# Edge scores of a graph attention layer: attention vector held in PSUM, made columns scaled and compared out of PSUM, late columns taken one gather at a time

## What was changed

The pieces of a group are reordered: columns 0 and 1, then 3 and 4 (the made ones of the late groups), then column 2. The attention vector is copied once into the free half of the PSUM bank that now holds only column 2, and the product reads it there. In the late groups the made columns are no longer copied to SBUF and then put through the leaky maximum with the others: VectorE scales them by 0.2 out of PSUM into SBUF and compares the result with PSUM. The leaky maximum covers the three fetched columns. Column 2's gather has a semaphore of its own, waited for later. The one-hot columns that VectorE writes between these steps are spread one by one, and the last now stands ahead of the product. PSUM's last piece is released after the product.

```diff
--- before.py
+++ after.py
@@ -55,11 +55,11 @@
 BEHIND = 4
 
 
-PIECES = [(0, 1), (2,), (3, 4)]
+PIECES = [(0, 1), (3, 4), (2,)]
 NP = len(PIECES)
-FETCHED = [j for piece in PIECES[:-1] for j in piece]
+MADE = PIECES[1]
+FETCHED = [j for piece in PIECES if piece != MADE for j in piece]
 FETCH_AFTER = (0, 2, 3)
-MADE = PIECES[-1]
 COUNTED = [(0, 1), (2,), (3, 4)]
 ROWS = (G + len(MADE)) * P
 MIX_BANKS = T
@@ -871,30 +871,59 @@
 
                 v.tensor_copy(idx_ring[:, b % 4, :, :], edge_ids[:, :, bass.ds(g * G, G)]).then_inc(sem("indices"), 1)
 
+            att_rows = banks[T + NP - 1][0:P, D:2 * D]
+
+            def row_sums(r):
+
+                return banks[T + r][0:P, 0:len(PIECES[r]) * D]
+
+            def part_of(rows, r):
+                return rows[:, PIECES[r][0] * D:(PIECES[r][-1] + 1) * D]
+
+            def leaky(rows, columns):
+
+                at = slice(columns[0] * D, (columns[-1] + 1) * D)
+                z = rows[:, at]
+                return v.scalar_tensor_tensor(scored_rows[:, at], z, 0.2, z, ALU.mult, ALU.max)
+
+            def weigh(rows):
+
+                cells = rows.rearrange("p (g c) -> p g c", g=G)
+                return v.tensor_tensor(cells, cells, att_rows.unsqueeze(1).to_broadcast([P, G, D]), ALU.mult)
+
+            def head_sums(s, rows):
+                return v.tensor_reduce(sc_ring[:, s, :, :].rearrange("p g h -> p (g h)"),
+                                       rows.rearrange("p (a c) -> p a c", c=HD), AX.X, ALU.add)
+
+            scored_rows = tc[:, :, :].rearrange("p t d -> p (t d)")
+
             def add_rows(g, *pieces):
 
                 s = g % 2
                 dve.wait_ge(sem(f"gathered{s}"), (g // 2 + 1) * (G * 16))
                 for r in pieces:
-                    columns = PIECES[r]
                     dve.wait_ge(sem("z_made"), g * NP + (r + 1))
-                    piece = gat[:, s, 0, columns[0] * D:(columns[-1] + 1) * D]
-                    v.tensor_tensor(piece, piece, banks[T + r][0:P, 0:len(columns) * D], ALU.add)\
-                        .then_inc(sem("z_read"), 1)
+                    if g == 0 and r == NP - 1:
+                        early.note(v.tensor_copy(att_rows, Vt(0, "att")))
+                    piece = part_of(gat[:, s, 0, :], r)
+                    ins = v.tensor_tensor(piece, piece, row_sums(r), ALU.add)
+                    if r < NP - 1:
+                        ins.then_inc(sem("z_read"), 1)
+                    else:
+                        early.note(ins)
 
             def score_rows(g):
 
                 s = g % 2
-                zl, zr = gat[:, s, 0, :], tc[:, :, :].rearrange("p t d -> p (t d)")
+                dve.wait_ge(sem("z_read"), g * NP + NP - 1)
+                early.fence()
+                early.link(leaky(gat[:, s, 0, :], range(G)))
+                weigh(scored_rows).then_inc(sem("z_read"), 1)
                 dve.wait_ge(sem("z_read"), (g + 1) * NP)
-                early.link(v.scalar_tensor_tensor(zr, zl, 0.2, zl, ALU.mult, ALU.max))
-                early.link(v.tensor_tensor(zl.rearrange("p (g c) -> p g c", g=G), zr.rearrange("p (g c) -> p g c", g=G),
-                                           Vt(0, "att").unsqueeze(1).to_broadcast([P, G, D]), ALU.mult))
                 if g >= 2:
                     for w in range(2):
                         after(dve, sem(f"scattered{w}"), scores_written(w, g - 1, 0, g - 1))
-                v.tensor_reduce(sc_ring[:, s, :, :].rearrange("p g h -> p (g h)"),
-                                zl.rearrange("p (a c) -> p a c", c=HD), AX.X, ALU.add).then_inc(sem("scored"), 1)
+                head_sums(s, scored_rows).then_inc(sem("scored"), 1)
                 copy_indices(g + 2, g + 2)
 
             early = Chain(dve, sem("edge_own"))
@@ -939,34 +968,48 @@
             def late_group(g, b, ch, segment):
 
                 s = b % 2
-                rows = len(FETCHED)
-                zl = gat[:, s, 0, :]
-                zr = tc[:, :, :].rearrange("p t d -> p (t d)")
-                dve.wait_ge(sem(f"late{s}"), g * (8 * rows) + (16 * rows - 8 * rows * (LATE + s)))
-                for r, columns in enumerate(PIECES[:-1]):
-                    dve.wait_ge(sem("z_made"), g * NP + (r + 1))
-                    piece = zl[:, columns[0] * D:(columns[-1] + 1) * D]
-                    v.tensor_tensor(piece, piece, banks[T + r][0:P, 0:len(columns) * D], ALU.add)\
-                        .then_inc(sem("z_read"), 1)
-                    if r == 0:
-                        dve.wait_ge(sem("onehot_used"), g - BEHIND)
-                        onehot_columns(g + (1 - BEHIND), 1 - s, (0, 1))
-                dve.wait_ge(sem("z_made"), g * NP + NP)
-                v.tensor_copy(zl[:, MADE[0] * D:], banks[T + NP - 1][0:P, 0:len(MADE) * D])\
-                    .then_inc(sem("z_read"), 1)
-                onehot_columns(g + (1 - BEHIND), 1 - s, (2,))
+                fetched = gat[:, s, 0, :]
+
+                def ready(r):
+
+                    n = 16 * len(PIECES[r])
+                    before = LATE // 2 * G * 16 if r == 0 else 0
+                    dve.wait_ge(sem(f"gathered{s}" if r == 0 else f"late{s}"),
+                                g * (n // 2) + (before + n - n // 2 * (LATE + s)))
+
+                def onehot_column(j):
+                    return onehot_columns(g + (1 - BEHIND), 1 - s, (j,))
+
+                def add_fetched(r):
+                    piece = part_of(fetched, r)
+                    return v.tensor_tensor(piece, piece, row_sums(r), ALU.add)
+
+                ready(0)
+                dve.wait_ge(sem("z_made"), g * NP + 1)
+                add_fetched(0).then_inc(sem("z_read"), 1)
+                dve.wait_ge(sem("onehot_used"), g - BEHIND)
+                onehot_column(0)
+                dve.wait_ge(sem("z_made"), g * NP + 2)
+                fifth = part_of(fetched, 1)
+                ch.note(v.tensor_scalar(fifth, row_sums(1), 0.2, None, ALU.mult))
+                onehot_column(1)
+                ch.fence()
+                v.tensor_tensor(part_of(scored_rows, 1), fifth, row_sums(1), ALU.max).then_inc(sem("z_read"), 1)
+                onehot_column(2)
+                ready(2)
+                dve.wait_ge(sem("z_made"), g * NP + 3)
+                ch.note(add_fetched(2))
+                onehot_column(3)
+                dve.wait_ge(sem("z_read"), g * NP + NP - 1)
+                ch.fence()
+                ch.note(leaky(fetched, FETCHED))
+                onehot_column(4).then_inc(sem("onehot"), 1)
+                ch.fence()
+                weigh(scored_rows).then_inc(sem("z_read"), 1)
                 dve.wait_ge(sem("z_read"), g * NP + NP)
-                ch.note(v.scalar_tensor_tensor(zr, zl, 0.2, zl, ALU.mult, ALU.max))
-                onehot_columns(g + (1 - BEHIND), 1 - s, (3,))
-                ch.fence()
-                ch.note(v.tensor_tensor(zl.rearrange("p (g c) -> p g c", g=G), zr.rearrange("p (g c) -> p g c", g=G),
-                                        Vt(0, "att").unsqueeze(1).to_broadcast([P, G, D]), ALU.mult))
-                onehot_columns(g + (1 - BEHIND), 1 - s, (4,)).then_inc(sem("onehot"), 1)
-                ch.fence()
                 for w in range(2):
                     after(dve, sem(f"scattered{w}"), scores_written(w, g - 1, 0, b - 1))
-                v.tensor_reduce(sc_ring[:, s, :, :].rearrange("p g h -> p (g h)"),
-                                zl.rearrange("p (a c) -> p a c", c=HD), AX.X, ALU.add).then_inc(sem("scored"), 1)
+                head_sums(s, scored_rows).then_inc(sem("scored"), 1)
                 if not (isinstance(g, int) and g + 2 >= NG):
                     copy_indices(g + 2, b + 2)
                 if b == 1:
@@ -1735,7 +1778,7 @@
                 p.indirect_dma_start(
                     out=gat[:, b % 2, 0, j * D:(j + 1) * D], out_offset=None, in_=xl_tab,
                     in_offset=bass.IndirectOffsetOnAxis(ap=idx_ring[:, b % 4, 0, j:j + 1], axis=0))\
-                    .then_inc(sem(f"late{b % 2}" if late else f"gathered{b % 2}"), 16)
+                    .then_inc(sem(f"late{b % 2}" if late and j not in PIECES[0] else f"gathered{b % 2}"), 16)
 
             def scatter(g, b, j):
                 static = isinstance(g, int)
```

## What the kernel has to compute

```python
xl = (x @ W_l).reshape(N, HEADS, HEAD_DIM)          # N = 625
xr = (x @ W_r).reshape(N, HEADS, HEAD_DIM)
e = xl[src] + xr[dst]                               # 20000 x 4 x 64
e = jnp.where(e >= 0, e, NEG_SLOPE * e)             # NEG_SLOPE = 0.2
score = jnp.einsum('ehd,hd->eh', e, att)
m = jax.ops.segment_max(score, dst, num_segments=N)
...
x = x + gnn(xn, ...) + mix(xn, ...)                 # then experts, a second graph layer and more experts
```

## Where the time went without the edit

| | before |
|---|---|
| time, median of 3 runs | 1285.03 us (1281.55 to 1287.8) |
| span of the profiled execution | 1281.2 us |
| TensorE matmul busy | 962.1 us (75%) |
| VectorE busy | 771.1 us (60%) |
| GpSimd busy | 471.1 us (37%) |
| ScalarE busy | 468.7 us (37%) |
| gathers of the edge part (L1735) | 120, mean 1362 ns |
| scatters of the edge part (L1745) | 160, mean 1349 ns |

### One profiled run, no edit

The page is one execution under the profiler, slowest core; times in us unless marked ns, Lnnn a source line. Parts: engine busy times, 40 slices in busy tenths (PEclk is TensorE's granted clock), DMA queues, the critical chain, the costliest instruction groups (busy, mean ns, idle before and its releaser), DMA issues.

```text
span 1281.2 us, 19622 instructions
## 1 busy us (share of the span) xinstructions
PE 962.1 (75%) x6816; PEld 835.0 (65%) x6816; DVE 771.1 (60%) x1800; ACT 468.7 (37%) x786; POOL 471.1 (37%) x371
## 2 busy tenths in 40 slices
PE   4387999688888878737625999926891992899992
PEld 1356887587778867627625899924691782788881
DVE  6368479767867676888675444324889657333322
ACT  2045756557765767135411111101460250111110
POOL 1448788878878787610002222130000000211103
PEclk9697999899999999877757999967896995899996
DMA  8942232222222222178005899850000002577662
GB/s 285 281 123 63 62 67 73 65 53 61 55 61 65 59 57 41 17 190 201 1 20 185 301 306 312 302 197 24 1 1 0 1 1 70 216 257 259 234 229 70
DMA packets 57996, 155.86 MB, mean 122 GB/s; under 512 B 23341, under 2 KB 33506, under 8 KB 49674
## 3 DMA queue, kind: packets, MB, share of 16 engines
q1 hardware_dynamic: 25500, 116.31, 27.6%
q0 software_dynamic: 25056, 24.10, 8.4%
q10 hardware_dynamic: 7378, 14.67, 3.5%
HBM read 133.82 MB, written 20.89 MB: 121 GB/s over the span
## 4 chain that ended last, share of the span: by engine, by line
PE 42%; DVE 19%; DMA 12%; issue 12%; POOL 10%; ACTq 2%; ACT 2%; POOLq 0%; DVEq 0%; SPq 0%
PE bank L697 13%; PE bank L708 6%; DMA pair_scores<-sc_ring,idx_ring 6%; POOL pair_scores L1745 4%; POOL arena L1735 4%; PE bank L645 4%; DMA arena<-row_tab,ids 4%; PE bank L481 3%; PE bank L443 3%; PE bank L433 3%; PE bank L459 2%; PE bank L634 2%; ACTq L1543 2%; POOL arena L1800 2%; PE bank L762 1%
## 5 line engine op out<-in xcount | busy, mean ns | idle before, releaser
L1790 POOL DMA_INDIRECT arena<-row_tab,ids x42 | 58.7, 1398 | 573.3 <-DVE ids L1312 505.5
L1745 POOL DMA_INDIRECT pair_scores<-sc_ring,idx_ring x160 | 215.9, 1349 | 70.4 <-issue 50.7
L697 PE MATMUL bank<-arena 128*128 128x128 f32 (+1 forms) x1616 | 198.3, 280 | 0.0
L1735 POOL DMA_INDIRECT arena<-xl_tab,idx_ring x120 | 163.4, 1362 | 93.3 <-issue 32.6
L697 PEld LDWEIGHTS bank<-arena 128*128 128x128 f32 (+1 forms) x1616 | 186.3, 189 | 7.7 <-issue 3.6
L1324 DVE TENSOR_TENSOR arena<-bank,arena 128x512 f32<-128x512 f32 (+2 forms) x76 | 37.2, 509 | 150.5 <-ACT arena L1628 150.5
L708 PE MATMUL bank<-arena 128*128 128x256 f32 (+1 forms) x404 | 99.0, 388 | 0.0
L459 PE MATMUL bank<-tab 125*128 125x314 bf16 x400 | 66.8, 321 | 32.5 <-DVE tab L916 32.5
L1515 ACT ACTIVATE late_ohT<-arena 125x875 fp32r<-125x875 f32 x100 | 90.7, 927 | 0.0
L1628 ACT ACTIVATE arena<-bank 128x512 f32<-128x512 f32 (+2 forms) x76 | 32.4, 450 | 147.7 <-PE bank L697 147.7
L481 PE MATMUL bank<-late_hi,late_ohT 125*125 125x256 f32 x500 | 84.1, 299 | 0.6 <-DVE arena L882 0.6
(11 more groups left out here) (308 smaller groups left out, 1929.3 us busy)
## 6 DMA issues: line engine op xcount, KB each, us to landing
arena<-in_exp SPq DMA_DIRECT2D x25, 1024.0 KB, 5.4
arena<-in_exp SPq DMA_DIRECT2D x17, 1364.0 KB
arena<-in_exp0o SPq DMA_DIRECT2D x25, 512.0 KB, 5.3
arena<-pair_scores SPq DMA_DIRECT2D x10, 1093.8 KB
arena<-in_exp1o SPq DMA_DIRECT2D x17, 640.0 KB
pair_scores<-cnt SPq DMA_DIRECT2D x5, 1093.8 KB
pair_scores<-cnt ACTq DMA_DIRECT2D x5, 1093.8 KB
slot_y<-arena ACTq DMA_DIRECT2D x42, 128.0 KB, 4.9
```

The source lines that it names most:

```text
L697: mm = pe.matmul(banks[1 + 2 * q + buf][0:rows, i * SLOTS:(i + 1) * SLOTS], w_in(s, q, k, m, rows), xsT[:, s, k, :], start=(k == 0), stop= ...
L1735: p.indirect_dma_start(out=gat[:, b % 2, 0, j * D:(j + 1) * D], out_offset=None, in_=xl_tab, in_offset=bass.IndirectOffsetOnAxis(ap=idx_ri ...
L1745: p.indirect_dma_start(out=pair_scores[which], in_=sc_ring[:, b % 2, j, :], in_offset=None, out_offset=bass.IndirectOffsetOnAxis(ap=idx_ri ...
L1790: p.indirect_dma_start(out=xs[:, s, :], out_offset=None, in_=tab, in_offset=bass.IndirectOffsetOnAxis(ap=ids[:, s, :], axis=0))\
```

## On the chip

The edit saved 1.5% of the run time.

The changed kernel takes 1263.31 us (median of 4 runs, 1259.28 to 1264.72) beside 1283.29 us for the kernel before in the same session: 0.985 of the time, 95% interval 0.982 to 0.987, some 20 us less. The profiled execution has a span of 1261.1 us.

The account below looks back on a forecast made before the run. GpSimd, issuing scatters and gathers one after another in the edge part, was to bind alone: 1.1 us less over 18 to 20 late turns, about 20 us, plus 1 us in early groups, giving 1265 us, range 1251 to 1279.

Parts of the forecast that it names:

- late turns: Edge part, rounds of eight GpSimd scatters and gathers: 14.2 us each before, forecast 13.1 us, over 18 to 20 turns.
- The loop between TensorE and VectorE: Edge part: made rows to VectorE, one-hots back to TensorE, 13.5 us a turn, forecast to fall to about 11 us.
- shorter maximum: VectorE's leaky maximum in the edge part, cut to 3 of 5 columns, forecast from 1.42 to about 0.85 us.
- GpSimd then binds alone: Edge part: with the loop at about 11 us, GpSimd's issuing alone sets the turn, forecast at 13.1 us.
- freed holds: GpSimd instructions stretched beside long VectorE operations with both inputs in SBUF (one gather 2.18 us); the change was to relieve some.
- The other side: GpSimd's turns keep their length, slower product and extra pass delay scores: 1292 us; slower given chance 0.05.

## Afterwards

### Why the time was right and the reasons only in part

The main cause of the measured 20 us is the shorter way from TensorE's rows to the next one-hots, above all that the last one-hot column is written ahead of the product. With that column put back behind the product, and all else as changed, the kernel took 1278.75 us, 0.998 of before (0.996 to 1.000), where the changed kernel stands at 0.985. With that column alone moved ahead in the kernel before, it took 1274.88 us, 0.994 of before (0.992 to 0.996). In the profiled executions the late turns, from their first scatter of scores to the last, took 307.6 us before and 289.6 us in the changed kernel, 300.0 us with the column put back and 299.1 us with it alone moved ahead: 10.4 and 8.5 of 18.0 us, about half, hang on this one column. TensorE's idling for one-hots fell by 20.3 us over the whole program.

- **The time.** The forecast was 1265 us in a range of 1251 to 1279, measured 1263.31 us. It said 13.1 us for a late turn, and fourteen late turns took 13.6 us each (14.2 us before): 0.6 us less, where 1.1 us in each of 18 to 20 turns was the sum. The sum came out because the late turns began 3.8 us earlier, where 1 us was forecast (kernels whose edits touch only late groups differ by 2.4 us there, so part of it is the difference between executions), because the last turns gained 9.0 us, more for each than the fourteen, and because 1.8 us were lost behind them.
- **The loop between TensorE and VectorE was seen**, at 13.5 us a turn before, and so was that the product leaves it. It had TensorE go 8.1 us from the one-hots to its last rows and VectorE 5.3 us back. It forecast 11 us after, with column 2's addition, the shorter maximum and two one-hot columns behind TensorE's last rows. The turn read closely took 12.4 us, 6.6 + 5.8 us: TensorE's leg to the made rows fell by 1.5 us, and VectorE's leg holds the scaling, the comparison, the addition of column 2, the maximum of three columns and four one-hot columns. In seven turns the loop was 11.7 us or less, since TensorE's counts start 11.7 us apart there without any idling. So 11 us was not far off for a plain turn. What the forecast left out is TensorE's own 11.7 us, and the turns with the count updates, every fourth, in which VectorE is busy without a break: 14.7 to 15.2 us after, 14.2 us before.
- **The step that failed: "GpSimd then binds alone".** The forecast took GpSimd's held instructions for the limit and the freed holds for the gain. But in the changed kernel GpSimd still waited 13.3 us in the late turns beyond its gap of 0.30 us between instructions (14.1 us before), with TensorE's work or VectorE's setting the turn. Most of what GpSimd saved came back as waiting. With the attention vector moved to PSUM alone in the kernel before, the excess length of its late instructions fell from 30.3 to 13.5 us, but its idle gaps grew from 14.1 to 23.9 us, and the kernel took 1278.12 us, 0.998 of before (0.996 to 1.000). With the vector back in SBUF in the changed kernel the excess rose from 13.8 to 19.1 us, the gaps shrank from 13.3 to 8.4 us, and the time was 1262.76 us, 0.987 of before (0.984 to 0.989), the same within the intervals. An instruction made shorter gains nothing where its engine is waited into step by another loop.
- **The shorter maximum** was counted too, as 1.42 to 0.85 us (it took 0.89 us). With the made columns copied to SBUF and the maximum over all five columns again, the kernel took 1258.72 us, 0.981 of before (0.978 to 0.985), no slower than the changed one. The two passes for the made columns, 0.69 and 0.67 us in place of one copy of 0.69 us, give back what the shorter maximum saves.
- **The wait for the late gather**, moved back to the head of the group, gave 1266.49 us, 0.988 of before (0.985 to 0.990): about 3 us more than the changed kernel, inside the uncertainty.
- **The other side**, slower because the holds stay and the scores come late, did not come about: the last group's first score scatter was at 520.07 us, before at 542.19 us.
- **Not shown:** which part carries the rest. With the one-hot column put back, 7.6 of the 18.0 us of the late turns stay gained. The new order of the pieces was not run by itself; TensorE's leg of 6.6 us in place of 8.1 us points to it, but that is argued from the timeline. In whole times the column looks worth 0.6% in the kernel before and 1.3% in the changed one, in the late turns 8.5 and 10.4 us; much of the unevenness arises behind the edge part, which took 732.0 us before, 733.8 us changed, 739.7 us with the column put back and 737.4 us with it moved alone, for a reason that stays open.

So the total was right by luck, through a cancelling of two errors: a gain put on GpSimd that was hardly there, and a loop, with TensorE's and VectorE's own work, that was thought to drop out of sight and went on setting the turn.

### What to carry to other kernels

Where two engines hand work back and forth each turn, add up the full loop, leg by leg, and look for operations in it that the other engine does not wait for: moving one of 1.5 us behind the hand-over was worth more here than the new homes of the operands. An engine that seems never to wait for more than its 0.30 us gap over a turn or two is not yet the limit; add its idle time over all turns, and try what a shorter instruction does to it. Undo each part of a bundled change alone, since the part in the title may be the one that does nothing. And look at the stretch that was changed beside the whole time: here the code behind it, the same in all kernels, differed by up to 10 us.

### What the runs showed of the hardware

GpSimd's gathers and scatters were held beside VectorE operations with two inputs in SBUF. In the kernel before, the leaky maximum (432.96 + 1.42) ended at 434.38 us and the gather that had started at 433.30 ended at 435.48, 1.10 us later. In the changed kernel the maximum (408.49 + 0.89) ended at 409.38 and the gather (408.84 + 1.64) at 410.48, again 1.10 us later. Taken over all stretched instructions of the late turns, 15 in the kernel before ended so, 1.07 to 1.12 us behind the leaky maximum, and 17 behind the product, for 8.6 and 7.0 us; in the changed kernel none did behind the product that reads PSUM, nor behind the scaling and comparing out of PSUM. With the vector back in SBUF 17 did again, for 7.9 us. The count updates, whose inputs are in SBUF too, held instructions in both kernels, for 12.8 us before and 5.5 us after. Behind single one-hot writes, with one input, a few ended about 0.1 us late. The Trainium skill, "SBUF — State Buffer", section "Who interferes with whom", says that a VectorE instruction with two SBUF inputs contends with a GpSimd instruction that reads SBUF; these traces agree, the scatters and gathers reading their indices from SBUF.

The product itself took the same time from either place: 1482 ns with the vector in SBUF and 1474 ns in PSUM, in the mean of the 21 instances between 237 and 530 us of two traces, the changed kernel with the vector in SBUF and as it is. In other runs the mean went from 1446 to 1488 ns, so there is no difference between the two places.
